# Masking one step earlier, the low half of phi ahead of power and centring, and the output bias added elsewhere

**Trace summary.** The page is one execution under the profiler, slowest core; times in us unless marked ns, Lnnn a source line. Parts: engine busy times, 40 slices in busy tenths (PEclk is TensorE's granted clock), DMA queues, the critical chain, the costliest instruction groups (busy, mean ns, idle before and its releaser), DMA issues. The chain is left out here.

```text
span 1934.9 us, 39920 instructions
## 1 busy us (share of the span) xinstructions
PE 1853.7 (96%) x13916; PEld 1297.6 (67%) x13916; DVE 1317.7 (68%) x2665; ACT 1262.7 (65%) x2030; POOL 1072.7 (55%) x981
## 2 busy tenths in 40 slices
PE   5899989899989999999999999999999999999998
PEld 3576767667776666666666666666666666666666
DVE  6678888888876777755678876555555555555556
ACT  5887877666736666666666666666666666666664
POOL 6567667666644555554555555455455455455453
PEclk9999999989999999999999999999999999999999
DMA  7778787988946655666667676676666667676667
GB/s 189 204 199 260 180 245 210 229 206 213 249 129 164 139 122 120 136 167 162 164 141 182 156 183 154 159 174 148 173 157 176 157 151 185 149 184 159 172 128 218
DMA packets 449188, 338.27 MB, mean 175 GB/s; under 512 B 225043, under 2 KB 430614, under 8 KB 449046
## 3 DMA queue, kind: packets, MB, share of 16 engines
q1 hardware_dynamic: 383958, 253.84, 47.7%
q0 software_dynamic: 48864, 66.88, 19.0%
q10 hardware_dynamic: 16224, 15.73, 2.5%
HBM read 185.61 MB, written 100.40 MB: 148 GB/s over the span
## 5 line engine op out<-in xcount | busy, mean ns | idle before, releaser
L2002 PE MATMUL pY<-w2s,hid 128*128 128x256 f16 x6144 | 756.7, 273 | 1.9 <-DVE hid L1847 1.8
L1987 PE MATMUL pH<-xgT,w1s 128*128 128x512 f16 (+1 forms) x3120 | 747.7, 376 | 1.3 <-PEq L329 1.3
L2002 PEld LDWEIGHTS pY<-w2s,hid 128*128 128x128 f16 x6144 | 599.8, 98 | 181.8 <-DVE yo L1863 3.9
L1761 POOL DMA_INDIRECT acc<-yo,idx x254 | 406.5, 1600 | 516.0 <-DVE yo L1863 443.0
L1847 DVE SCALAR_TENSOR_TENSOR hid<-gel,cur,hid 128x512 f16<-128x512 f32 (+1 forms) x520 | 384.5, 740 | 448.4 <-ACT hid L1786 349.5
L1783 ACT ACTIVATE gel<-pH,cur 128x512 f32<-128x512 f32 (+1 forms) x520 | 353.9, 680 | 482.7 <-PE pH L1987 411.5
L1987 PEld LDWEIGHTS pH<-xgT,w1s 128*128 128x128 f16 x3120 | 305.2, 98 | 252.3 <-DMA xgT<-xg 1.6
L1786 ACT ACTIVATE hid<-gel,cur 128x512 f16<-128x512 f32 (+1 forms) x520 | 372.0, 715 | 17.1
L224 POOL DMA_INDIRECT xg<-table,idx x256 | 292.8, 1144 | 111.9 <-issue 59.0
L742 POOL TENSOR_TENSOR phk<-phik,phk 128x256 f16<-128x256 f32 x128 | 93.5, 731 | 169.4 <-ACT phk L832 169.3
L1863 DVE TENSOR_SCALAR yo<-pY,gains,cur 128x256 f32<-128x256 f32 x256 | 121.6, 537 | 13.8 <-PE pY L2002 12.3
(11 more groups left out here) (248 smaller groups left out, 2046.4 us busy)
## 6 DMA issues: line engine op xcount, KB each, us to landing
stage<-in_w SPq DMA_DIRECT2D x160, 512.0 KB, 5.0
xring<-in_x SPq DMA_DIRECT2D x16, 1024.0 KB, 6.5
x2ring<-in_x SPq DMA_DIRECT2D x16, 1024.0 KB, 6.8
table<-xhl SPq DMA_DIRECT2D x32, 512.0 KB, 4.1
mix<-x2ring SPq DMA_DIRECT2D x32, 512.0 KB
acc<-zeros SPq DMA_DIRECT2D x16, 1024.0 KB, 5.4
fmix<-mix SPq DMA_DIRECT2D x48, 256.0 KB
facc<-acc SPq DMA_DIRECT2D x48, 256.0 KB
```

The source lines that it names most:

```text
L1761: g.indirect_dma_start(acc, bass.IndirectOffsetOnAxis(ap=idx[q][:, s:s + 1], axis=0), yo[i][:, s, :], None, compute_op=ALU.add).then_inc(a ...
L1987: last = t.matmul(pH[hc % 4][:, tok], w[:, aw, c, hc * P:(hc + 1) * P], xgT[i][:, ad, c, tok], start=k == 0 and c == 0, stop=k == 2 and c ...
L2002: last = t.matmul(pY[s // 2][:, s % 2, :], hid[:, hc % 4, ad, s * P:(s + 1) * P], w[:, aw, hc, :], start=hc == 0 and k == 0 and s % 2 == 0 ...
```

**Timings so far.**

| what | value |
|---|---|
| time, median of three | 1935.5 us (1933.32 to 1935.91) |
| the profiled execution | 1936.62 us, its span 1934.9 us |
| TensorE matmul busy | 1853.7 us (96%) |
| VectorE, ScalarE, GpSimd busy | 1317.7, 1262.7, 1072.7 us |
| from 400 to 500 us (first part): TensorE, VectorE, GpSimd busy | 90.68, 85.67, 63.78 us of 100 |
| granted TensorE clock from 400 to 500 us | 0.95 of full speed |
| from 1500 to 1600 us (experts): TensorE, VectorE, GpSimd busy | 100.00, 54.66, 52.53 us of 100 |
| granted TensorE clock from 1500 to 1600 us | 1.00 of full speed |
| GpSimd, additions of bo_all to x2ring | 64, 85.5 us busy, 1341 ns each |

**Reference program.**

```python
xn = _layernorm(x)
# attention, 16 heads of 16, feature map elu + 1
Q = feature_map(xn @ Wq.T + bq); K = feature_map(xn @ Wk.T + bk); V = xn @ Wv.T + bv
KV = einsum('bshd,bshe->bhde', K, V); K_sum = K.sum(axis=1)
Z = 1.0 / (einsum('bshd,bhd->bsh', Q, K_sum) + 1e-06)
attn = einsum('bshd,bhde,bsh->bshe', Q, KV, Z).reshape(b, s, E) @ Wo.T + bo
# experts, 8 of hidden size 1024, each takes its 256 best tokens of a sequence
g, m = top_k(transpose(softmax(xn @ gate_w)), 256)
ffn = scatter_add(g * (gelu(xn[m] @ w1) @ w2)).astype(bfloat16)
out = x + attn + ffn
```

**Modification.** VectorE does the masking (`blocks_out`) at the end of step 1's work instead of in step 2 after `split_rest`. GpSimd's `norm` is split: the power becomes `root`, and in step 3 the low half of phi (`key_low`) is formed ahead of the power and the centring of the next batch, in step 4 ahead of that step's centring. GpSimd adds the output bias no longer to `x2ring` in the first part, but in the expert part: to `fmix` in each finishing quarter, and to `lmix` in body 4 (`b == G1`).

```diff
@@ -721,6 +720,8 @@
                     pool.wait_ge(consts, 1)
                     pool.wait_ge(aggr_done, value)
                     g.tensor_scalar(veps[:, :], moments[:, :, 1], 1e-5, None, ALU.add).then_inc(veps_done, 1)
+
+                def root(n):
                     pool.wait_ge(veps_done, at(veps_done, n))
                     pool.wait_ge(rstd_done, at(rstd_done, n, -1))
                     g.tensor_tensor(rpow[:, :], veps[:, :], minus_half[:, :], ALU.pow).then_inc(rpow_done, 1)
@@ -734,6 +735,7 @@
 
                 later_consts()
                 norm(0)
+                root(0)
                 for j in range(HALF):
                     centre(0, j)
 
@@ -749,12 +751,6 @@
                         first = HEADS + c * (P // HD)
                         g.tensor_scalar(ksz[:, c, first:first + P // HD], head_mask[:, :].rearrange("p (b i) -> p b i", i=HD)[:, :, 0],
                                         ksring[:, m % 2, c:c + 1], None, ALU.mult).then_inc(ksz_done, 1)
-
-                def add_bo(m, u):
-
-                    pool.wait_ge(x2_in, at(x2_in, m))
-                    tiles = x2ring[:, ds(m % 2, 1), 2 * u:2 * u + 2, :].rearrange("p o j d -> p (o j) d")
-                    g.tensor_tensor(tiles, tiles, bo_all[:, :].unsqueeze(1).to_broadcast([P, 2, D]), ALU.add).then_inc(bo_done, 1)
 
                 centre(0, HALF)
                 for n in range(NB):
@@ -764,26 +760,24 @@
                             centre(n, HALF + 1 + j)
                         if nxt and j == HALF - 1:
                             norm(n + 1)
-                        if nxt and j >= HALF - 1:
+                        if nxt and j > HALF:
                             centre(n + 1, j - (HALF - 1))
                         if j > 0:
                             key_low(n, j - 1)
                         elif n > 0:
                             key_low(n - 1, NT - 1)
-                        if n >= LAG and j in (1, 2, 5, 6):
-                            add_bo(n - LAG, (1, 2, 5, 6).index(j))
+                        if nxt and j == HALF - 1:
+                            root(n + 1)
+                        if nxt and j in (HALF - 1, HALF):
+                            centre(n + 1, j - (HALF - 1))
                         if n > 0 and j == HALF:
                             sums_of(n - 1)
                 key_low(NB - 1, NT - 1)
-                for u in range(4):
-                    add_bo(NB - LAG, u)
                 sums_of(NB - 1)
                 pool.wait_ge(picks_done, at(picks_done, 0))
                 for h in range(2):
                     pool.wait_ge(row_out[h], at(row_out[h], GB - 1))
                 gather(pool, 0, 0, 0)
-                for u in range(4):
-                    add_bo(NB - 1, u)
 
             @block.scalar
             def _(act):
@@ -1100,7 +1094,7 @@
                     v.tensor_tensor(qz_of(m, h)[:, c, :], q, banks_z[not alone][c][h][:, :], ALU.mult).then_inc(qz_done, 1)
 
                 def add_x(m, u, alone=False):
-                    dve.wait_ge(bo_done, at(bo_done, m, u))
+                    dve.wait_ge(x2_in, at(x2_in, m))
                     dve.wait_ge(out_mm, at(out_mm, m, u))
                     tiles = x2ring[:, ds(m % 2, 1), 2 * u:2 * u + 2, :].rearrange("p o j d -> p (o j) d")
                     v.tensor_tensor(tiles, tiles, pair(banks_o[not alone][u]), ALU.add).then_inc(mix_done, 1)
@@ -1185,7 +1179,6 @@
                         if s2:
                             if j == 2:
                                 split_rest(m)
-                                blocks_out(m)
                             if j == 3:
                                 folded_out(m)
                             if j == 5:
@@ -1206,6 +1199,8 @@
                             low(n, j + HALF)
                         elif nxt and j > HALF:
                             low(n + 1, j - HALF - 1)
+                        if s2 and j == 1:
+                            blocks_out(m)
                         if j == 1 and n > 0:
                             gate_probs(n - 1, 1)
                         if j == 0 and n == 1:
@@ -1535,6 +1530,8 @@
             added = [event(f"added{i}", step=64) for i in range(2)]
             fin_in = [event(f"fin_in{i}", step=32) for i in range(2)]
             fin_cast = event("fin_cast")
+            fin_bo = event("fin_bo")
+            lbo_done = event("lbo_done", per=LP)
             fin_done = event("fin_done")
 
             lmix_in = event("lmix_in", per=LP, step=16)
@@ -1749,6 +1746,18 @@
                             if q == 2 and isinstance(b, int) and b + 1 in (G1, G2):
                                 pool.wait_ge(picks_done, at(picks_done, (b + 1) // GB))
                             gather(pool, b, q + 2, column_of(b * 4 + q + 2))
+                        if isinstance(b, int) and b == G1:
+                            if q == 0:
+                                pool.wait_ge(lmix_in, at(lmix_in, 0, LP - 1))
+                            for k in (2 * q, 2 * q + 1):
+                                g.tensor_tensor(lmix[:, piece_of(k), :], lmix[:, piece_of(k), :],
+                                                bo_all[:, :].unsqueeze(1).to_broadcast([P, HALF, D]), ALU.add).then_inc(lbo_done, 1)
+                        if fin:
+                            value = held(pool, at(fin_in[i], 2 * b, q // 2 - FIN0 // 2))
+                            pool.wait_ge(consts, 1)
+                            pool.wait_ge(fin_in[i], value)
+                            g.tensor_tensor(fmix[:, i, :, :], fmix[:, i, :, :],
+                                            bo_all[:, :].unsqueeze(1).to_broadcast([P, 2, D]), ALU.add).then_inc(fin_bo, 1)
                         if in_halves(b, q):
                             pool.wait_ge(y_done, at(y_done, 4 * b, 2 * 3 + q - 3))
                         else:
@@ -1871,13 +1880,14 @@
                 def finish(b, q):
                     i = q % 2
                     dve.wait_ge(fin_in[i], at(fin_in[i], 2 * b, q // 2 - FIN0 // 2))
+                    dve.wait_ge(fin_bo, at(fin_bo, 4 * b, q - FIN0))
                     v.tensor_copy(fffn[:, i, :, :], facc[:, i, :, :]).then_inc(fin_cast, 1)
                     dve.wait_ge(fin_cast, at(fin_cast, 4 * b, q - FIN0))
                     v.tensor_tensor(fmix[:, i, :, :], fmix[:, i, :, :], fffn[:, i, :, :], ALU.add).then_inc(fin_done, 1)
 
                 def finish_last(i):
                     if i == 0:
-                        dve.wait_ge(lmix_in, at(lmix_in, 0, LP - 1))
+                        dve.wait_ge(lbo_done, at(lbo_done, 0, LP - 1))
                     if i % 2 == 0:
                         dve.wait_ge(lacc_in[i], at(lacc_in[i], 0))
                         if i > 0:
```

More of the change, by code:

```diff
@@ L141, in block_program @@
         scales = sb("scales", [P, E, 5], F32)
+        bo_all = sb("bo_all", [P, D], F32)
         consts = event("consts")
@@ L358, in block_program @@
             bo_row = sb("bo_row", [1, D], F32)
-            bo_all = sb("bo_all", [P, D], F32)
             bvT = sb("bvT", [P, DC], F32)
@@ L490, in block_program @@
             q_done = event("q_done", per=4, credit=2)
-            bo_done = event("bo_done", per=4)
             ksz_done = event("ksz_done", per=DC)
```

**After the run.** Run time went down by 0.96%.

The changed kernel takes 1915.69 us (median of 4 runs, 1912.86 to 1917.35), against 1934.41 us before (median of 4, 1931.38 to 1935.91): 18.7 us less, a ratio of 0.9904 with a 95% interval of 0.9884 to 0.9923. The two profiled executions lie further apart, spans of 1934.9 and 1911.0 us. A count by position takes those 23.9 us apart. The first scatter of the expert part starts at 605.73 us before and at 561.47 us after, so the first part gained 44.3 us; what follows took 1329.2 us before and 1349.5 us after, so the expert part lost 20.3 us.

A forecast was written before the change was run, and what follows sets the result against it. The prediction took TensorE's first-part waits as the limit: at most 2.6 us gained per batch, 2 us taken over 14 batches, 28 us, with the bias's move free in the expert part; 1908 us, between 1888 and 1930.

The forecast's parts named there:

- The late mask stops TensorE once per batch: First part, second fold: TensorE waits for VectorE's masked kvT, 27.4 us over 14 batches; masking about 2.5 us earlier ends it.
- The low half of phi would be the next wait: First part, third key sum: GpSimd's low half, begun at 464.03, can follow the norm step from 461.4, 2.6 us sooner.
- 2.6 us per batch as a bound: First part: gain per batch at most 2.6 us, some kept by new waits; 2 us taken over 14 batches, 28 us.
- The bias's additions leave a part where GpSimd is not the limit: First part: 85.5 us of GpSimd's bias additions leave, where GpSimd is not the limit, and come back in the expert part.
- one addition of 1.34 us per quarter fits into GpSimd's idle time: Expert part: GpSimd idles 7.70 us per quarter waiting for yo; one addition of about 1.34 us fits, TensorE should not notice.
- The way to a slower kernel: Expert part: VectorE's finishing waits for GpSimd's addition, 48 times 1.34 us, ending at 1972 us; slower given 0.07.

**Why the prediction was right, and where it was not.**

The main cause: the kernel is 18.7 us faster because in the first part TensorE no longer stops at its second fold for VectorE's mask, and because the low half of phi (the low half of the key features, from GpSimd) comes early enough that the stop does not just move there. With these two edits alone the kernel took 1902.52 us against 1932.71 before. In ten batches (341.4 us before, 307.1 after) TensorE's wait for the mask fell from 19.4 us to none and the one for the low half from 10.5 only to 9.9; the same matmuls took 293.8 us in place of 309.8, at a granted clock of 1.00 in place of 0.95. The bias's move, laid on top, gave the first part some 10 us more and cost the expert part 20.3, of which 17.1 fell into the four quarters of body 4 (where GpSimd also adds the bias to `lmix`), and so left 1915.69.

- *The late mask stops TensorE once per batch, and what follows runs slower; the earlier mask ends both.* Right: 25.1 us of waiting between 100 and 530 us became none in the steady batches, and the faster matmuls are nearly half of what ten batches gained.
- *The low half of phi would be the next wait, at the third key sum behind the fold (TensorE sums the key features of each step), and its new place opens it.* Right for the third key sum, and the edit was needed: with the masking alone the kernel got slower, 1950.56 us, with 51.1 us of waiting for the low half from 100 to 560 us; with the low half alone it took 1924.96 us against 1935.89; with both, 1902.52. What the step did not see is a wait at the first key sum, 1.3 us in a middle batch after the change: VectorE makes the key feature for it behind the mask now. So 1.3 of the 2.36 us at the fold came back one step further on.
- *2.6 us per batch as a bound, 2 us taken, 28 us over 14 batches.* For the two edits that this sum was about it was near: they gained 30.2 us by the medians (34.4 between the profiles, up to the first scatter), and a middle batch went from 34.11 to 31.41 us, 2.7 us. That the bound fits is partly luck, as it counted only the chain through the norm step to the third key sum, where TensorE does not wait now. The full change gained more, 3.0 us in a middle batch (31.09 us) and about 39 us in the part by the medians (44.3 between the profiles); 4.2 us of the rest came at the end of the part. This comes from the bias leaving.
- *The bias's additions leave a part where GpSimd is not the limit.* The forecast put the gain from this at nothing, and this step failed. GpSimd was not the limit, but VectorE beside it was 86% busy, and its two-input instructions last longer beside GpSimd's additions. In the kernel before the low half of x took 0.47 us (median) with GpSimd idle and 0.89 when it began beside an addition, the small product for the gate 0.19 and 0.83. In a middle batch, with the two other edits in place, that product stands between the mask and the next key feature: without the additions it took 0.19 us in place of 0.51, TensorE's wait at the first key sum fell from 1.64 to 1.32 us, and the batch by the same 0.3 us. The move alone made the first part 17.7 us shorter between the profiles, about 10.5 by the medians, and 9.8 (profiles) on top of the two other edits.
- *In the expert part one addition of 1.34 us per quarter fits into GpSimd's idle time, and TensorE should not notice.* True for quarters that only finish, which stay at 20.84 us. It failed for body 4, where each quarter has two more additions of 2.5 us to lmix, which the estimate left out, and it failed in its yardstick. What counts is not GpSimd's idle time but which VectorE instructions run beside it: one that makes the low half of expert weights (w1s) lasted 7.59 us in place of 1.28, others, for the low half of the hidden layer (hid), 2.18 and once 6.69 in place of 0.73.
- *The way to a slower kernel, that the finishing would wait for GpSimd's addition in each of 48 quarters.* That wait shows in 2 quarters, 1.3 us. The loss came by another way.

That the total came within 8 us of the forecast (1908) is luck in part, since two errors met: some 11 us more from the first part by the medians, and 20 us lost in a part that was to be neutral.

The loss in body 4 has two paths to the same late VectorE. With the finishing's addition put ahead of those to lmix, the quarters stayed at about 25 us: in three of them the finishing's cast was held up (1.97 to 2.56 us in place of 0.42), in the fourth a hid (6.69). With GpSimd's additions to lmix replaced by multiplications of like length that read one input (which leaves the bias out of the last four sequences), w1s and the cast were short, but the finishing waited 6.8 us for the addition queued behind, and the four quarters were 10.8 us over those before. With both they were 6.7 us over. These last 6.7 us stay open. The 18 us that the masking alone costs are seen as waits, two per batch for the low half (1.6 and 2.9 us in a middle batch) in place of 2.4 for the mask and 0.85 for the low half; that this sum would come out larger was not worked out beforehand.

The Trainium skill's page "SBUF — State Buffer", section "Who interferes with whom", says that a VectorE instruction with two SBUF inputs contends with a GpSimd instruction that reads SBUF, and its section "Summary: rules for kernel authors" that the one that comes second is blocked entirely until the first is done. The trace agrees in that w1s ended only 1.1 us behind GpSimd's three additions in a row, after 7.59 us. It differs on what decides: by the profile w1s began at 887.96 and the first addition at 888.58, yet w1s lost. By that rule the one-input multiplications would shut VectorE out as the additions do; here a w1s wholly beside one took 1.27 us, its usual length, though some hid beside them took up to 1.67 us in place of 0.73, so here they do so less.

**What to carry to other kernels.**

Before removing the wait that a trace shows, look for what the engine will wait for next and when that is ready; here the first edit alone lost 18 us and the pair won 30. Work moved to an idle engine is to be judged by what runs beside it: here GpSimd's two-input additions in SBUF held up VectorE's two-input instructions and casts, whether GpSimd had time or not. A short burst can cost more than many additions spread evenly, here eight to lmix in four quarters 17.1 us and 44 to fmix, one in each of the other quarters, about 3, so average idle time says little about it.

**What the runs showed that I had not expected.**

VectorE can lose against several GpSimd instructions in a row: one two-input instruction of 1.28 us lasted 7.59 us, across two additions to lmix and one to fmix. In two other quarters the two engines alternated: two hid of 2.18 us each, and the two additions about 5.5 us in place of 4.67. The few of VectorE's MAX8, FIND_INDEX8 and MATCH_REPLACE8 that lay beside additions to lmix or fmix kept their 0.67 to 0.69 us. The cast has only one SBUF input and was still held up, for 1.97 to 2.56 us in place of 0.42.

Removing TensorE's longer waits also gave back clock, 0.95 to 1.00 of the upper level in the first part, and with it 16.0 us of matmul time in ten batches, nearly as much as the 19.4 us of waiting itself. A wait of 3.16 us was followed by matmuls at the lower rate (six pKV in 1.44 us), one of 1.32 us was not (0.81 us). The length of the wait alone does not decide it: with the low half alone, waits of 2.35 us were followed by 0.81 us in one batch and by 1.44 in another.
